# A boundary and the query, key and value products as one block by batches, and high and low down weights in one wide product

**Trace summary.** One profiled execution on the slowest core, in us unless ns is written; L12 is line 12 of the kernel. 1 busy time (PEld: TensorE's weight loads), 2 busy tenths in 40 slices (PEclk: granted clock), 3 DMA queues, 4 the chain that ended last, 5 costly groups with the idle time before them and its releaser, 6 DMA issues. The chain is left out here.

```text
span 1383.4 us, 19876 instructions
## 1 busy us (share of the span) xinstructions
PE 1032.3 (75%) x5294; PEld 620.3 (45%) x5294; DVE 976.1 (71%) x1944; ACT 723.5 (52%) x1456; POOL 432.8 (31%) x503
## 2 busy tenths in 40 slices
PE   5488878754789950357999999999999845988830
PEld 2122222222678840254555545455555333777720
DVE  4899999977855538546787877777787257835646
ACT  5766545447334422422766767667667576334422
POOL 0176666652054437050101010101100071034444
PEclk9799999995779985576999999999999966989975
DMA  2030000033023353032000000000000101024424
GB/s 77 24 66 1 0 0 0 0 90 121 1 62 122 122 170 88 1 101 59 22 17 15 23 15 23 15 23 15 16 22 16 53 20 61 1 66 130 129 92 126
DMA packets 60513, 69.39 MB, mean 50 GB/s; under 512 B 9708, under 2 KB 50274, under 8 KB 60450
## 3 DMA queue, kind: packets, MB, share of 16 engines
q1 hardware_dynamic: 51570, 47.57, 11.9%
q0 software_dynamic: 7584, 20.72, 5.1%
q10 hardware_dynamic: 1296, 0.31, 0.1%
HBM read 39.48 MB, written 20.71 MB: 44 GB/s over the span
## 5 line engine op out<-in xcount | busy, mean ns | idle before, releaser
L1867 DVE TENSOR_REDUCE mx<-PS 128x1 f32<-128x512 f32 x512 | 326.5, 684 | 117.0 <-PE PS L1745 114.3
L1844 ACT ACTIVATE probs<-PS 128x512 f32<-128x512 f32 x512 | 277.9, 602 | 133.2 <-PE PS L1754 129.9
L1754 PE MATMUL PS<-qT_max,kT 128*128 128x512 f32 x512 | 224.6, 445 | 2.9 <-ACT qT_max L1834 0.7
L1745 PE MATMUL PS<-kT,qT 128*128 128x512 f32 x512 | 197.4, 412 | 16.8 <-issue 16.5
L804 POOL TENSOR_TENSOR hC<-h,Cb 128x1024 f32<-128x1024 f32 x64 | 150.6, 2353 | 73.6 <-DVE h L781 72.4
L1754 PEld LDWEIGHTS PS<-qT_max,kT 128*128 128x128 f32 x512 | 96.1, 189 | 134.9 <-ACT probs L1844 114.7
L1765 PE MATMUL PS<-probs,v_rows 128*32 128x512 f32 x1024 | 137.1, 607 | 13.8 <-DVE o L1890 13.2
L673 PE MATMUL PS<-hC,ident 128*128 128x512 f32 x256 | 129.2, 628 | 22.4 <-POOL hC L804 21.9
L781 DVE TENSOR_TENSOR_SCAN h<-dA,PS 128x1024 f32<-128x1024 f32 x64 | 145.5, 2275 | 0.0
L1745 PEld LDWEIGHTS PS<-kT,qT 128*128 128x128 f32 x512 | 98.6, 194 | 40.1 <-issue 16.8
L185 PE MATMUL PS<-ident,YN 128*128 128x128 f32 x96 | 26.0, 448 | 115.5 <-ACT YN L255 115.5
(11 more groups left out here) (372 smaller groups left out, 2110.9 us busy)
## 6 DMA issues: line engine op xcount, KB each, us to landing
kT<-k_turned SPq DMA_DIRECT2D x128, 64.0 KB, 2.0
ys_silu<-ty_silu SPq DMA_DIRECT2D x47, 128.0 KB, 1.7
ys_gelu<-ty_gelu SPq DMA_DIRECT2D x47, 128.0 KB, 1.7
w_lo_raw<-in_L_ffn_w SPq DMA_DIRECT2D x1, 2816.0 KB
w_lo_raw<-in_L_ffn_w SPq DMA_DIRECT2D x2, 1408.0 KB, 8.0
X<-in_L_attn_x SPq DMA_DIRECT2D x4, 512.0 KB, 6.6
x_silu<-X SPq DMA_DIRECT2D x1, 2048.0 KB, 7.5
xs_silu<-YN SPq DMA_DIRECT2D x1, 2048.0 KB, 7.5
```

Source lines behind the costliest of these rows:

```text
L1745: pe.matmul(PS[:, (NX * p + c) % MB, :], QT[:, p, i * P:(i + 1) * P], KT[:, p, h, :], start=True, stop=True).then_inc(s_ps.handle, 1)
L1754: pe.matmul(PS[:, SB0 + (NX * p + n) % SB, :], KT[:, p, h, k * P:(k + 1) * P], QM[:, p, :], start=True, stop=True)\
L1844: act.activation(PT[:, (TB * p + k) % PB_, h, :], PS[:, SB0 + (NX * p + n) % SB, :], ACT.Exp, scale=float(HD) ** -0.5).then_inc(p_ready.ha ...
L1867: dve.tensor_reduce(mx[:, p, c:c + 1], PS[:, (NX * p + c) % MB, :], AX.X, ALU.max).then_inc(max_done.handle, 1)
```

**Old kernel.**

| what | value |
|---|---|
| time, median of 3 runs | 1381.85 us (1380.43 to 1387.42) |
| the profiled execution | 1385.52 us, span 1383.4 us |
| busy PE / DVE / ACT / POOL | 1032.3 / 976.1 / 723.5 / 432.8 us |
| 400 to 500 us (silu tile loop) | PE busy 96.54 of 100 us, granted clock 0.96 and 1.00 |
| 1250 to 1300 us (gelu tile loop) | PE busy 44.23 of 50 us, granted clock 1.00 |
| 520 to 580 us (boundary) | DVE busy 48.4 of 60 us, PE 8.9 us, granted clock 0.50 |
| 580 to 610 us (the products block) | PE busy 22.5, DVE 16.8, ACT 5.7, POOL 19.8 of 30 us |

**Task.**

```python
def _L0_ffn_ref(...):                      # H = 176, E = 16, K = 2 experts per token
    out = shared                           # silu(xf @ sw1) @ sw2
    for e in range(E):
        out = out + combine[:, e:e + 1] * (jax.nn.silu(xf @ w1[e]) @ w2[e])
...
def _L1_attn_ref(x, Wq, Wk, Wv, Wo):       # 32 heads, 8 key heads, head width 8
    q = jnp.einsum('bsd,ed->bse', x, Wq)...
    k = jnp.einsum('bsd,ed->bse', x, Wk)...
    v = jnp.einsum('bsd,ed->bse', x, Wv)...
    q, k = _apply_rope(q, k, s)
...
def _L1_ffn_ref(...):                      # gated experts, width 128, 2 per token, 2 shared
    y = jax.nn.gelu(x @ g + gb) * (x @ w1 + b1)
    out = y @ w2 + b2
...
x = x + _layernorm(_L0_ffn_ref(_layernorm(x), ...))
x = x + _layernorm(_L1_attn_ref(_layernorm(x), ...))
x = x + _layernorm(_L1_ffn_ref(_layernorm(x), ...))
```

**Modification.** First, in both tile loops the low and the high down weights lie side by side in one tensor, and one matmul of 512 columns multiplies the high part of the hidden rows by both; the low part of the hidden rows is multiplied by the high weights as before. The two half banks are added up when the bank is read, by a DVE reduction of 512 values to 256 in place of the copy of 256. The load of a tile's expert number is written behind the down product instead of ahead of the transpose, which is the same place in the stream of instructions.
Second, the boundary ahead of attention and the block of products become one block by batches. The projection weights are loaded without a wait for the tile loop's stores, and transposed and split ahead of the first batch; each engine then runs over seven rounds: y of batch n, x of batch n-1, the split of batch n-2, products and rotation of batch n-3. The zeroing of the key and query buffers moves from POOL to DVE, ahead of the first combination.

```diff
+    W2_BYTES = 2 * (NE + 1) * D * 4
+    W2_BOTH = over("w2_both", [HALF, 2, 2 * (NE + 1), D], F32R, W2_AT - W2_BYTES)
+    W2H, W2L = (W2_BOTH[:, x, :, :] for x in range(2))
...
-                        to = PS[:, (7, 4)[g % 2], 0:D]
+                        to = PS[:, (7, 4)[g % 2], :].rearrange("p (x d) -> p x d", x=2)
+
+                        def of_expert(j):
+                            return bass.ds(e, 1) if nh == 1 else bass.ds(e * nh + j, 1)
+
+                        def both(j, start, stop):
+                            return pe.matmul(to, HTH[0:rows, g % 2, j, :], WDB[:, :, of_expert(j), :].rearrange("p x o d -> p x (o d)"), start=start, stop=stop)
+
+                        both(0, True, False)
                         if gelu:
-                            pe.matmul(to, OH[:, g:g + 1].to_broadcast([3 * SLOT, P]), b2p[:, :], start=True, stop=False)
-                        n = 0
-                        for h_, w_ in ((HTH, WDH), (HTL, WDH), (HTH, WDL)):
-                            for j in range(nh):
-                                at_ = bass.ds(e, 1) if nh == 1 else bass.ds(e * nh + j, 1)
-                                ins = pe.matmul(to, h_[0:rows, g % 2, j, :], w_[:, at_, :].rearrange("p o d -> p (o d)"),
-                                                start=n == 0 and not gelu, stop=n == 3 * nh - 1)
-                                n += 1
+                            pe.matmul(to[:, HI_AT, :], OH[:, g:g + 1].to_broadcast([3 * SLOT, P]), b2p[:, :], start=False, stop=False)
+                        for j in range(nh):
+                            ins = pe.matmul(to[:, HI_AT, :], HTL[0:rows, g % 2, j, :], WDH[:, of_expert(j), :].rearrange("p o d -> p (o d)"),
+                                            start=False, stop=nh == 1)
+                        for j in range(1, nh):
+                            ins = both(j, False, j == nh - 1)
                         ins.then_inc(y_psum.handle, 1)
...
-                    expert = {}
+                    def expert_of(g):
+                        return eng.value_load(eid[0:1, g:g + 1], min_val=0, max_val=NE - 1)
+
+                    expert = {0: expert_of(0)}
                     for g in range(-2, NTILE + 1):
                         if g + 2 < NTILE:
-                            expert[g + 2] = eng.value_load(eid[0:1, g + 2:g + 3], min_val=0, max_val=NE - 1)
                             turn_x(g + 2)
                         if 0 <= g + 1 < NTILE:
                             up(g + 1, expert[g + 1])
@@ -1031,6 +1043,8 @@
                             turn_h(g)
                         if 0 <= g - 1 < NTILE:
                             down(g - 1, expert.pop(g - 1))
+                        if g + 3 < NTILE:
+                            expert[g + 3] = expert_of(g + 3)
...
-                        dve.tensor_copy(TY[:, g % 4, :], PS[:, (7, 4)[g % 2], 0:D]).then_inc(y_out.handle, 1)
+                        bank = PS[:, (7, 4)[g % 2], :]
+                        dve.tensor_reduce(TY[:, g % 4, :], bank.rearrange("p (x d) -> p d x", x=2), AX.X, ALU.add).then_inc(y_out.handle, 1)
...
+    WD_BOTH = over("w_down_both", [P, 2, E1, D], F32R, G_AT["w_down_lo"])
+    WDL_, WDH_ = (WD_BOTH[:, x, :, :] for x in range(2))
...
-            def load_projections(eng):
-                for i in range(4):
-                    eng.wait_ge(stored[i].handle, stored[i].at(16 * len(range(i, NTILE, 4))))
-                eng.dma_start(X[:, :, :], x_kept.rearrange("(t p) d -> p t d", p=P)).then_inc(x_back.handle, 16)
-                eng.dma_start(w_raw[:, 0:KD, :], a["L1_attn_Wq"].rearrange("(j p) d -> p j d", p=P)).then_inc(qkv_in.handle, 16)
-                eng.dma_start(w_raw[0:NKV * HD, 2, :], a["L1_attn_Wk"]).then_inc(qkv_in.handle, 16)
-                eng.dma_start(w_raw[NKV * HD:, 2, :], a["L1_attn_Wv"]).then_inc(qkv_in.handle, 16)
-                eng.dma_start(w_raw[:, 3:3 + KD, :], a["L1_attn_Wo"].rearrange("(j p) d -> p j d", p=P)).then_inc(qkv_in.handle, 16)
...
-            def clear_keys(eng):
-                pool.memset(KT[:, :, :, :].bitcast(F32), 0.0)
-
-            combined_boundary(ys0, YC_A, "silu_to_attn", lambda t: YN[:, t, :], False, split=(XH, XL), loads=load_projections,
-                              clear=clear_keys, x_back=x_back)
-            x_back.base += 16
...
+            yq = sb(s0, "yn_silu_to_attn", [P, 2 * TB, D])
+            xT_lo, keys_clear = sem("xT_lo"), sem("keys_clear")
+
+            def pairs(q):
+                return range(q * TB // 2, (q + 1) * TB // 2)
+
+            def tiles_of(q):
+                return range(q * TB, (q + 1) * TB)
+
+            def two_tiles(xT, n):
+                return xT[:, :, 2 * n * P:(2 * n + 2) * P].rearrange("p k (i q) -> p i k q", i=2)
+
+            def two_banked(n):
+                return PS[:, n % 4, :].rearrange("p (i k q) -> p i k q", i=2, k=KD)
+
+            def groups(eng, y, x, turned, last):
+
+                for n in range(NB + 3):
+                    for what, q in ((y, n), (x, n - 1), (turned, n - 2), (last, n - 3)):
+                        if 0 <= q < NB:
+                            what(eng, q)
...
-                    for t in range(NT):
-                        tok = slice(t * P, (t + 1) * P)
-                        if t >= 4:
-                            eng.wait_ge(qkv_used.handle, qkv_used.at(t - 3))
-                            eng.wait_ge(v_copied.handle, v_copied.at(t - 3))
-                        n = 0
-                        for x_, w_ in ((XH, WH), (XL, WH), (XH, WL)):
-                            for k in range(KD):
-                                ins = pe.matmul(PS[:, 4 + t % 4, 0:QKV], x_[:, k, tok], w_[:, k, :], start=n == 0, stop=n == 3 * KD - 1)
-                                n += 1
-                        ins.then_inc(qkv_ps.handle, 1)
...
+                @block.sync
+                def _(eng):
+                    eng.dma_start(w_raw[:, 0:KD, :], a["L1_attn_Wq"].rearrange("(j p) d -> p j d", p=P)).then_inc(qkv_in.handle, 16)
+                    eng.dma_start(w_raw[0:NKV * HD, 2, :], a["L1_attn_Wk"]).then_inc(qkv_in.handle, 16)
+                    eng.dma_start(w_raw[NKV * HD:, 2, :], a["L1_attn_Wv"]).then_inc(qkv_in.handle, 16)
+                    eng.dma_start(w_raw[:, 3:3 + KD, :], a["L1_attn_Wo"].rearrange("(j p) d -> p j d", p=P)).then_inc(qkv_in.handle, 16)
+                    for to, src in ((cos, "rope_cos"), (sin, "rope_sin")):
+                        eng.dma_start(to[:, :, :], a[src].rearrange("(i p) d -> p i d", p=P)).then_inc(qkv_in.handle, 16)
+                    for i in range(4):
+                        eng.wait_ge(stored[i].handle, stored[i].at(16 * len(range(i, NTILE, 4))))
+                    eng.dma_start(X[:, :, :], x_kept.rearrange("(t p) d -> p t d", p=P)).then_inc(x_back.handle, 16)
 
                 @block.gpsimd
                 def _(eng):
-
-                    pool.memset(Qs[:, :, :, :, :], 0.0).then_inc(pool_chain.handle, 1)
...
-                    for p in range(NU):
-                        ins = pool.memset(Vs[:, p, :, VW * p + HD:VW * p + HD + 1], 1.0)
-                    ins.then_inc(row_zeros.handle, 1)
+                    for i in range(4):
+                        eng.wait_ge(stored[i].handle, stored[i].at(16 * len(range(i, NTILE, 4))))
+                    for q in range(NB):
+                        for c in range(2):
+                            for t in tiles_of(q):
+                                pool.indirect_dma_start(out=YC_A[c][:, t, :], out_offset=None, in_=ys0[:, :],
+                                                        in_offset=bass.IndirectOffsetOnAxis(ap=slot_of[:, c * NT + t:c * NT + t + 1], axis=0)).then_inc(y_loaded[q].handle, 16)
+                    eng.wait_ge(row_zeros.handle, row_zeros.at(1))
...
+                @block.tensor
+                def _(eng):
+                    eng.wait_ge(qkv_in.handle, qkv_in.at(16 * 6))
+                    for j in range(5):
+                        for k in range(KD):
+                            ins = pe.transpose(PS[:, 2 * (j // 3) + k, (j % 3) * P:(j % 3 + 1) * P], w_raw[:, j, k * P:(k + 1) * P], ident[:, :])
+                    ins.then_inc(wt_ps.handle, 1)
+                    eng.wait_ge(wt_ready.handle, wt_ready.at(2))
+                    for q in range(NB):
+                        for t in tiles_of(q):
+                            n = t // 2
+                            if t % 2 == 0 and n >= 4:
+                                eng.wait_ge(xT_lo.handle, xT_lo.at(n - 3))
+                            eng.wait_ge(xn_ready.handle, xn_ready.at(t + 1))
+                            for k in range(KD):
+                                ins = pe.transpose(PS[:, n % 4, (2 * (t % 2) + k) * P:(2 * (t % 2) + k + 1) * P], YN[:, t, k * P:(k + 1) * P], ident[:, :])
+                            if t % 2 == 1:
+                                ins.then_inc(xT_ps.handle, 1)
+                        for t in tiles_of(q):
```

(169 more changed lines are left out.)

26 lines of the change are left out of this document (5 added, 21 removed).

**Forecast.** TensorE was taken to bound the tile loops and DVE the stretch between the silu loop and attention. About minus 4 us in the loops and minus 6 in that stretch gave minus 10 us, 1372 us, range 1362 to 1381.

**Effect.** The edit saved 1.6% of the run time.

The changed kernel takes 1361.78 us (median of 4 runs, 1360.94 to 1363.69); the kernel before took 1384.62 us beside it. The ratio is 0.9844, 95% interval 0.9817 to 0.987: 21.6 us less (the two medians themselves lie 22.8 us apart). The direction was the one forecast and the size was about twice the forecast of 10 us; 1361.78 lies 0.2 us under the lower end of the range.

A forecast was written before the change was run, and what follows sets the result against it.

The forecast's parts named there:

- 27 ns beside each matmul, twice per silu tile and once per gelu tile, 4 us: Tile loops: 134 ns per matmul against 107 needed; the 27 ns beside the columns go, over 47 tiles each, about 4 us.
- The longer read-out, a reduction instead of a copy: Tile loops: the reduction takes DVE 0.68 us instead of 0.42, and hides as DVE is busy 27 of 50 us.
- DVE sets the pace between the silu loop and attention, minus 6 us: From first gathered rows at 520.0 us to last rotation at 605.9, 86 us; the last rotation would end near 600 us.
- minus 4 for a slow scalar instruction: Before attention: a four-element scalar instruction took 4.31 us beside a POOL memset, which moves to DVE's earlier idle time: minus 4.
- minus 6 for the split of the projection weights and the wait ahead of it: Before attention: 4.0 us idle before the low projection weights and the split itself move to DVE's earlier idle time: minus 6.
- plus 4 for new waits: Boundary block: DVE waits each round for four normalisations on ACT, and the last batch's products wait behind the third's: plus 4.
- The 2.5 us per round that the prediction gave the wait ahead of x's scaling: Boundary block: DVE waits in each round for four normalisations on ACT before it can scale x, some 2.5 us.
- The attention loop itself, forecast to stay: Attention loop: it and the rest of the kernel stay as they are.
- The strongest way to the other side: Boundary block: ACT waits and TensorE at 1.2 GHz give back 20 us, about 1388 us; slower by over 0.5% had chance 0.10.

**Why the prediction had the direction and missed the size.**

**The main cause.** Of the 21.6 us gained, the two tile loops gave 17.3 us (silu 97.6 to 87.3, gelu 91.1 to 84.1). They gained because TensorE's array had been waiting once per tile for its own instruction stream, and the new down products shorten that wait. The number that shows it: with the expert's number made a constant, so that nothing is computed on it, the kernel before ran its loops in 80.7 and 72.9 us with the very same matmuls, and the wide products ran them in 80.6 and 73.5. The new down products are worth 10.3 and 7.0 us where the address work is there, and nothing where it isn't. In the instruction listing they make a silu tile's stream on TensorE 27 instructions instead of 31 (two matmuls and two address computations less) and a gelu tile's 26 instead of 27 (one matmul less).

**The step that failed: 27 ns beside each matmul, twice per silu tile and once per gelu tile, 4 us.** The two loops gave 17.3 us in its place, and for another reason. The prediction had 134 ns for each of 373 matmuls, took 107 ns for 256 columns off, and called the rest an overhead that goes with each matmul. The division was off to begin with: 134 ns is the whole 50 us over 373, idle time and all, while the 48.3 us of busy time give 129.5. And the average over the loop mixed two things. Inside a tile the loads follow each other at 0.23 us for two, 115 ns for each matmul, which leaves 8 ns and not 27; the rest stood in one place, ahead of the transposes. The weight loads of the kernel before (timeline, two loads in a line):

```profile
471.90 0.30 PEld L1014 LDWEIGHTS PS<-w_hi,hth_silu 88*128 88x128 f32 x2
472.13 0.30 PEld L1014 LDWEIGHTS PS<-w_hi,htl_silu 88*128 88x128 f32 x2
472.37 0.30 PEld L1014 LDWEIGHTS PS<-w_lo,hth_silu 88*128 88x128 f32 x2
472.94 0.20 PEld L977 LDWEIGHTS PS<-ident,xg_silu 128*128 128x128 f32 x2 [0.27 <-issue]
```

and of the changed one:

```profile
442.23 0.19 PEld L1017 LDWEIGHTS PS<-w_both,hth_silu 88*128 88x128 f32 x1
442.34 0.42 PEld L1023 LDWEIGHTS PS<-w_both,htl_silu 88*128 88x128 f32 x2
442.70 0.19 PEld L1017 LDWEIGHTS PS<-w_both,hth_silu 88*128 88x128 f32 x1
443.02 0.20 PEld L981 LDWEIGHTS PS<-ident,xg_silu 128*128 128x128 f32 x2
```

Before, the step from the last pair to the transposes is 0.57 us where the pairs before it take 0.23: 0.34 us more, of which the profile puts 0.27 down as idle. From the first load of the down product to the transposes it is 1.04 us before (471.90 to 472.94) and 0.79 us after (442.23 to 443.02): 0.25 us, about what a tile gained (0.22). The profile marked the place in that line ("issue" means that the engine waited for nothing that the profile shows), and the group of those loads had 4.8 us of it in 40 us. The prediction had this gap in view as part of an average and priced it as if it went with the matmuls.

**How fast the loads follow each other.** In the silu loop products of 176 and of 256 columns, both with 128 columns of weights, follow each other at about 115 ns, and transposes with 88 columns of weights at 85 ns (0.17 us for the two at 471.73 us). So the products of 176 columns are paced by their weight loads and not by their columns. This is near what the Trainium skill has in "TensorE: Matmul & The Clock Gate", section "LDWEIGHTS (loading the stationary operand)": a weight load takes as many nanoseconds as it has columns of weights divided by 1.2, which gives 107 and 73 ns. At that rate 256 columns at 2.4 GHz take as long as a load (107 ns), so a wide product should save hardly any array time, and with the expert's number a constant it saved none: 80.6 against 80.7 us.

**What of the gap went by which part.** In the silu loop the new layout gives the wide product and the low product of one half of the hidden width the same address: two address computations per tile instead of four. With narrow products alone, two computations less were worth 3.9 us of the 97.6; with wide products, two more cost 13.0 us. In the gelu loop the number of computations is two before and after, and the loop still gained 7.0 us, by one product less and another order around them; but with one computation per tile narrow and wide ran alike (79.5 and 80.1 us). The parts don't add up one by one, and the length of the stream alone doesn't order the runs: with wide products and four address computations a silu tile has 29 instructions and the loop took 100.3 us, 2.7 more than the kernel before with 31. So in the silu loop the wide product brought nothing while the four computations stayed; the 10.3 us came only with two of the computations gone as well. What the runs do show is that the loop moves by 4 to 13 us when only address computations are added or taken away, with the same number of matmuls and columns. How long each kind of instruction takes the sequencer, and why the same step is worth 11.6 us in one loop and 3.9 in the other, stays open.

The Trainium skill, "Advanced Engine Details and Errata", section "Sequencer Loop", has the sequencer push engine instructions into a queue and start control instructions in its own code. The runs agree in kind: the load of a register was free while no address work stood beside it, and two address computations more slowed the loop by up to 13.0 us. The price of one such instruction isn't shown by these runs.

**The longer read-out, a reduction instead of a copy, was forecast to hide behind TensorE: right.** It took 0.68 us instead of the copy's 0.41, as a reduction of 512 values elsewhere in the kernel had it, and TensorE's wait list from 400 to 490 us shows DVE with 0.3 us once.

**DVE sets the pace between the silu loop and attention, minus 6 us: right, 6.9 measured (86.0 to 79.0 us).** The terms behind it were minus 4 for a slow scalar instruction, minus 6 for the split of the projection weights and the wait ahead of it, and plus 4 for new waits. The first two came out as forecast, the third by other terms than its own. In that stretch DVE's busy time fell from 65.2 to 58.3 us and its idle time stayed (20.7 and 20.8). Of the 7 us of busy time, 4.1 are the scalar instruction that had taken 4.31 us beside POOL's memset of the keys: no such instruction is left, since the memset now runs on DVE, 5.18 us, before the block's first work. All four profiled kernels that zero the keys on POOL in this stretch have such an instruction beside the memset (4.3 to 4.7 us), and none of the four that zero them on DVE has. A further 1.5 us are the split of the projection weights, now ahead of the first combination. The idle time changed its place, as the longest waits show; kernel before, from 519 to 606 us, then the changed one from 510 to 590 us (us in total, times, longest):

```profile
DVE xnT_lo L225 <- ACT xnT_hi L260: 6.7, 3, 2.6
DVE rot L1581 <- PE PS L1547: 4.6, 5, 2.4
DVE wqkv_lo L1571 <- ACT wo_hi L1555: 4.0, 1, 4.0
```

```profile
DVE xnT_lo L1716 <- ACT xnT_hi L1645: 11.4, 4, 3.5
DVE mv L137 <- ACT mv L1636: 6.7, 3, 2.2
```

The waits for the weights and for the products (8.6 us) are gone, and the waits for ACT's high parts and second normalisation grew from 7.0 (0.3 of it for the normalisation) to 18.1 us. The 2.5 us per round that the prediction gave the wait ahead of x's scaling were 2.2 us, three times. Its sum did not count that the wait for the high parts would grow by 4.7 us; the rotations, packed back to back at 0.87 us instead of 1.04, and the 4.6 us no longer spent on waiting for products made up for it. That the total came within 1 us of the forecast is in part luck: misses of either sign cancelled. With the boundary alone changed the whole kernel gained 3.7 us (ratio 0.9973, 0.9958 to 0.9988): less than the stretch by itself, as attention's start then came 2.4 us later after the last rotation. The attention loop itself, forecast to stay, did: 444.1 us from its first to its last maximum, and 444.6 before.

**The strongest way to the other side: half of it happened.** It had DVE wait for ACT twice in every round while TensorE stays at 1.2 GHz, and 1388 us in the end. DVE did wait over 2 us for ACT in five of the seven rounds, in two of them twice (2.24 and 2.62 us, 4.9 together). TensorE didn't stay at 1.2 GHz: the granted clock was 0.67 from 540 to 560 us, 0.70 from 560 to 580 and 1.00 from 580 to 589 (2.4 GHz), so that the last batch's products came at 0.35 us a pair instead of 0.64. That this is why the waits cost nothing in sum is argued and not shown; no run held the clock low.

**What to carry to other kernels.**

Where a matmul-bound loop reads a register for its addresses, look for "issue" idle of the weight loads at one place per iteration before pricing anything by busy time per matmul; the cheapest test is to make the index a constant, which gives the loop's floor in one run (here 17 and 18 us under the kernel before). Then lay out operands so that products share an address. Here the shared address and the wide product together paid 10.3 us in one loop with the same columns; the wide product with the addresses left as many as before paid nothing there (100.3 against 97.6 us). With the number a constant, and so no gap, the wide product paid nothing either (80.6 against 80.7).
When stages are fused by batches, add up an engine's busy time and its waits separately: here the waits moved from the products and the weights to ACT at the same sum (20.7 and 20.8 us), and the gain was the work that left the stretch.

**What the runs showed of the hardware that was not expected.**

- Address work on TensorE's own instruction stream sets the pace of a loop whose array looks 96% busy: 97.6 us with it, 80.7 without, same matmuls.
- Loading the register from SBUF once per tile cost nothing by itself (80.7 us with and without).
- Two address computations more per tile cost 13.0 us over 47 tiles with wide products, 0.28 us a tile; two less saved 3.9 us with narrow ones, 0.08 us a tile.
- A DVE instruction of four elements per partition took 4.3 to 4.7 us beside a POOL memset of 5.24 us in four kernels, and about 0.17 us elsewhere.
